# Two mixture-of-experts layers on one core: order of the down projection and the transposes in a TensorE round

## The chip, the core and the metric

One core of one Trainium2 chip runs the whole program: TensorE (PE; its weight loads are shown apart as PEld), VectorE (DVE), ScalarE (ACT), GpSimd (POOL) and the SyncE queue (SP), with 16 DMA engines. The metric is device time in microseconds (us) of one execution. All tensors are float32.

## What is computed

The input x has 2048 tokens of width 256. Four residual steps follow each other: multi-head attention over a context, a mixture of experts, attention over the context with a mask, and a second mixture of experts. The two mixtures are what matters here. Cut to that:

```
layer 0: probs = softmax(xt @ gate.T); the top 2 of 16 experts, with their probabilities as weights
  h = silu(xt @ W1.T + B1) * (xt @ W3.T + B3)          # 176 wide, SwiGLU product
  y += weight * (h @ W2.T + B2)
layer 1: scores = sigmoid(x @ gate); the top 6 of 32 experts, weights normed to sum 1
  act = silu(x @ wg) * (x @ wu)                        # 96 wide
  routed += weight * (act @ wd)
```

Each layer has a shared expert too, which the kernel does within the attention stages.

## The kernel before

The program runs in stages with a barrier between them: setup, `attend_heads`, `experts` of layer 0, `attend_masked`, `experts` of layer 1, `finish`. The attention stages route each token: a row with the normed token is written to the lists of its experts in HBM. A table in SBUF (`tab`) then tells for every tile of 128 rows which expert it is of and where its rows stand.

An expert stage (`experts`, from line 1016) goes over these tiles: 48 in layer 0, 128 in layer 1. For a tile t

- SP loads its 128 rows (line 1045) and its places and weights (line 1049) into one of 16 buffers. In the first rounds it also writes zeros behind each list (line 1060).
- TensorE transposes the rows in two halves (`turn_rows`, line 1083), ScalarE copies the result to SBUF (`keep_rowsT`, line 1130).
- TensorE multiplies by the gate and up weights of the expert (`gate_up`, line 1090), two accumulating matmuls of 352 columns in layer 0 and 192 in layer 1.
- In layer 0 VectorE adds the bias (line 1169). ScalarE takes SiLU of the gate half (line 1140), VectorE multiplies it by the other half (`hidden`, line 1175). This is the SwiGLU product.
- TensorE transposes the product (`turn_hidden`, line 1097; two halves of 88 columns in layer 0, one of 96 in layer 1), VectorE copies the result to SBUF (`keep_hiddenT`, line 1180).
- TensorE multiplies that by the down weights (`down`, line 1104; two accumulating matmuls in layer 0, one in layer 1).
- The result is scaled by the token's weight, on ScalarE in layer 0 (line 1147) and on VectorE in layer 1 (line 1187), and POOL sends it to HBM with an indirect DMA (line 1217).

The order of the work is written out by hand: each engine goes through rounds, and `step` of the engine says what one round does for which tile. In round t TensorE does the rows of tile t, the product's transpose of tile t-3, down of tile t-4, and gate and up of tile t-1. VectorE does in round t the copy of tile t-3, in layer 1 the scaling of tile t-4, in layer 0 the bias of tile t-1, and the product of tile t-1. ScalarE does the copy of the rows of tile t, in layer 0 the scaling of tile t-4, and SiLU of tile t-1. All buffers between the engines are double, and each hand-over is a semaphore: the product's transpose waits for the product (and for the copy of the tile before the last, whose PSUM bank it takes over), down waits for the copy (and for the scaling of the tile before the last).

The experts' numbers are only known at run time. So `pipeline` (line 81) runs rounds in blocks, the first and last written out and the ones between in a hardware loop of 16 rounds, and ahead of each block the engine that needs expert numbers loads a block of them from `tab` into registers (`table_values`, line 104; TENSOR_LOAD of line 107 in the profile): SP and TensorE in both layers, VectorE in layer 0 for its bias. TensorE's blocks begin in layer 0 at rounds 0, 16, 20 and 36, in layer 1 at rounds 0, 16, 20, 36, 52, 68, 84, 100 and 116. A matmul with an expert's weights is preceded by a register operation of TensorE's sequencer that sets the address (FUSED_REGOPS in the profile, ISA in the order; PEldq and PEq mark the sequencer).

Of the kernel before, what the change touches and what calls it, by code (L numbers as in the profile page):

```python
# [63 lines left out]
def exists(tile, count):  # L64

    return not isinstance(tile, int) or 0 <= tile < count


def wait_reuse(eng, sem, tile, lag, each=1):

    if not isinstance(tile, int) or tile - lag >= 0:
        eng.wait_ge(sem, (tile - lag + 1) * each)
# [8 lines left out]
def pipeline(eng, step, tiles, unroll, lead, lag, load=None):  # L81

    first = unroll + lag
    rounds = (tiles - lead - first) // unroll

    def peeled(start, stop):
        for i0 in range(start, stop, unroll):  # L90
            count = min(unroll, stop - i0)
            values = load(i0, count) if load else None
            for i in range(i0, i0 + count):
                step(i // unroll, i % unroll, *([values[i - i0:]] if load else []))

    peeled(-lead, first)
    with eng.Fori(1, 1 + rounds) as u:
        values = load(u * unroll + lag, unroll) if load else None
        for j in range(unroll):
            step(u, j + lag, *([values[j:]] if load else []))  # L100
    peeled(first + rounds * unroll, tiles + lag)


def table_values(nc, m, engine, row, first, count, most):

    at = first + TAB_PAD
    return nc.values_load_multi_w_load_instructions(
        m.tab[0:1, row, bass.ds(at, count)], engines=[engine], min_val=0, max_val=most,
        skip_runtime_bounds_check_because="the tables' entries are clamped where they are made, and zero beside them")[1]
# [115 lines left out]
def weights_count(l):  # L225

    return 16 * (2 * NT + l.bias)
# [345 lines left out]
def tile_of(u, j, by, unroll=2):  # L573

    uu, jj = shifted(u, j, by, unroll)
    return uu * unroll + jj, jj, uu
# [439 lines left out]
def experts(nc, m, l):  # L1016

    ctx = ExitStack()
    with ctx:
# [6 lines left out]
        f, fc, kc, n = l.f, l.fchunk, l.f // l.fchunk, l.tiles  # L1026
# [12 lines left out]
        with nc.Block() as block:  # L1039
# [35 lines left out]
            @block.tensor  # L1075
            def _(pe):
                mm = nc.tensor.matmul

                def turn_rows(t, k, r):
                    pe.wait_ge(s_in[k], (r + 1) * 16)  # L1080
                    wait_reuse(pe, s_xT, t, 2)
                    for c in range(DC):
                        last = nc.tensor.transpose(xT_ps[k % 2][:, c * P:(c + 1) * P], rows[:, k, c * P:(c + 1) * P], m.ident[:, :])  # L1083
                    last.then_inc(s_xT_ps, 1)

                def gate_up(t, k, e):
                    pe.wait_ge(s_xT, t + 1)
                    wait_reuse(pe, s_hid, t, 2)
                    for c in range(DC):
                        last = mm(gu_ps[k % 2][:, 0:2 * f], xT[:, k % 2, c, :], m.w_in[:, c, bass.ds(e * (2 * f), 2 * f)], start=(c == 0), stop=(c == DC - 1))  # L1090
                    last.then_inc(s_gu_ps, 1)

                def turn_hidden(t, k):
                    pe.wait_ge(s_hid, t + 1)
                    wait_reuse(pe, s_hT, t, 2)
                    for c in range(kc):
                        last = nc.tensor.transpose(hT_ps[k % 2][0:fc, c * P:(c + 1) * P], hid[:, k % 2, c * fc:(c + 1) * fc], m.ident[:, :])  # L1097
                    last.then_inc(s_hT_ps, 1)

                def down(t, k, e):  # L1100
                    pe.wait_ge(s_hT, t + 1)
                    wait_reuse(pe, s_y, t, 2)
                    for c in range(kc):
                        last = mm(y_ps[k % 2][:, 0:D], hT[:, k % 2, c, :], w_out[:, c, bass.ds(e * D, D)], start=(c == 0), stop=(c == kc - 1))  # L1104
                    last.then_inc(s_y_ps, 1)

                def step(u, j, e):
                    t, k, r = tile_of(u, j, 0, RING)
                    p1, q1, _r = tile_of(u, j, -1, RING)
                    p3, q3, _r = tile_of(u, j, -3, RING)  # L1110
                    p4, q4, _r = tile_of(u, j, -4, RING)
                    if exists(t, n):
                        turn_rows(t, k, r)
                    if exists(p3, n):
                        turn_hidden(p3, q3)
                    if exists(p4, n):
                        down(p4, q4, e[0])
                    if exists(p1, n):
                        gate_up(p1, q1, e[3])

                pe.wait_ge(m.sem_weights[l.n], weights_count(l))
                pipeline(pe, step, n, RING, 0, 4,
                         lambda i, count: table_values(nc, m, mybir.EngineType.PE, 0, i - 4, count + 4, l.experts - 1))

# [514 lines left out]
```

## Time and profile before

| | us |
|---|---|
| median of 3 runs | 794.91 |
| lowest, highest | 788.53, 797.46 |
| the profiled execution, device time | 792.95 |
| its span from first to last instruction | 791.1 |
| PE busy in the span | 597.2 (75%) |
| DVE busy | 439.0 (55%) |
| POOL busy | 362.3 (46%) |
| ACT busy | 309.8 (39%) |

The profile is of one execution. Times on the time line run from the first instruction. A row of the time line merges instructions of one line that follow each other: start, the time that they took, engine, line, what was written and read, how many, and in brackets how long the engine had been idle and what ended it. The ends of matmuls are modelled, so a matmul's length is longer than the distance to the next one; distances between starts say how fast TensorE goes. The granted clock is a share of TensorE's full speed of 2.4 GHz.

### The profile page before, as it was taken

The page shows a single profiled execution, that of the slowest core. Times are in us where ns is not written, and L with a number is a line of the kernel's source. Part 1 is how long each engine was busy: PE and PEld are TensorE (multiplying, and loading weights), DVE is VectorE, ACT ScalarE, POOL GpSimd, SP SyncE. Part 2 cuts the span into 40 slices and gives each one's busy share as a digit, 9 for nine tenths or more (in the row PEclk, how much of TensorE's full clock was granted, in tenths as well). Part 3 has the DMA queues.
Part 4 walks back from the last instruction along what each step waited for, and adds up shares of the span by engine and source line. Part 5 has one row for each costly group of instructions (what it writes and reads, how often), then busy time and mean ns, then how long its engine had stood idle before and what let it go on. Part 6 is the DMA issues. An engine that isn't in the chain of part 4 may idle for free. (4 is left out here: it accounts for less than half of the span.)

```text
span 791.1 us, 16343 instructions
## 1 busy us (share of the span) xinstructions
PE 597.2 (75%) x3754; PEld 505.4 (64%) x3755; DVE 439.0 (55%) x1609; ACT 309.8 (39%) x948; POOL 362.3 (46%) x411
## 2 busy tenths in 40 slices
PE   1799999975599898917878766538779999999200
PEld 1588888865377676715766655437668888898100
DVE  3477777753244443436668665205446666666298
ACT  2677777732244343414344342113233333444000
POOL 4133444340033333422877787505446666666640
PEclk9899999996699999965789898659999999999655
DMA  6644444410475321025766673237766666343397
GB/s 149 185 113 119 121 129 116 173 39 23 101 191 139 94 68 25 29 84 146 259 211 218 226 244 121 105 88 219 210 191 180 184 184 188 88 122 87 109 355 305
DMA packets 104741, 117.44 MB, mean 148 GB/s; under 512 B 41501, under 2 KB 90460, under 8 KB 104546
## 3 DMA queue, kind: packets, MB, share of 16 engines
q1 hardware_dynamic: 87490, 76.95, 35.0%
q0 software_dynamic: 14592, 37.30, 13.1%
q10 hardware_dynamic: 2592, 2.41, 0.9%
q8 instruction: 28, 0.46, 0.3%
q14 instruction: 39, 0.32, 0.1%
HBM read 69.29 MB, written 53.58 MB: 155 GB/s over the span
## 5 line engine op out<-in xcount | busy, mean ns | idle before, releaser
L1217 POOL DMA_INDIRECT results<-moe_y,moe_place_and_weight x176 | 172.5, 980 | 213.4 <-ACT moe_y L1147 107.0
L1090 PE MATMUL bank<-w_in,moe_rowsT 128*128 x704 | 173.7, 369 | 0.0
L514 POOL DMA_INDIRECT lists<-route_rows,route_slots x128 | 126.5, 988 | 91.0 <-DVE route_slots L496 60.6
L1090 PEld LDWEIGHTS bank<-w_in,moe_rowsT 128*128 128x128 f32 x704 | 129.5, 194 | 20.3 <-issue 1.2
L1104 PE MATMUL banks<-w_out,moe_hiddenT 96*128 (+1 forms) x448 | 129.1, 388 | 6.0 <-DVE moe_hiddenT L1180 5.9
L1083 PE MATMUL bank<-ident,moe_rows 128*128 128x128 f32 x352 | 70.8, 284 | 40.1 <-DMA moe_rows<-lists 33.7
L1130 ACT ACTIVATE moe_rowsT<-bank 128x256 f32<-128x256 f32 x176 | 66.8, 380 | 58.8 <-PE bank L1083 58.2
L1083 PEld LDWEIGHTS bank<-ident,moe_rows 128*128 128x128 f32 x352 | 48.5, 144 | 63.0 <-DMA moe_rows<-lists 37.0
L1104 PEld LDWEIGHTS banks<-w_out,moe_hiddenT 96*128 96x128 f32 (+1 forms) x448 | 71.9, 192 | 12.2 <-issue 8.5
L1175 DVE TENSOR_TENSOR moe_hidden<-bank,moe_silu 128x96 f32<-128x96 f32 x128 | 33.0, 258 | 76.6 <-ACT moe_silu L1140 73.3
L1140 ACT ACTIVATE moe_silu<-bank 128x96 f32<-128x96 f32 x128 | 32.1, 251 | 106.4 <-PE bank L1090 106.4
L1180 DVE COPY moe_hiddenT<-bank 96x128 f32<-96x128 f32 (+1 forms) x176 | 55.5, 315 | 25.8 <-PE bank L1097 16.8
L1187 DVE TENSOR_SCALAR moe_y<-banks,moe_place_and_weight 128x256 f32<-128x256 f32 x128 | 61.9, 484 | 10.3 <-PE banks L1104 6.8
L1097 PE MATMUL bank<-ident,moe_hidden 128*96 128x128 f32 (+1 forms) x224 | 53.6, 274 | 0.5 <-DVE moe_hidden L1175 0.4
L1169 DVE TENSOR_TENSOR moe_gate_up<-bank,bias_in 128x352 f32<-128x352 f32 x48 | 25.1, 524 | 51.3 <-PE bank L1090 51.2
L369 POOL TENSOR_TENSOR norm_rstd<-norm_var_eps,mhalf 128x2 f32<-128x2 f32 x37 | 26.4, 715 | 51.1 <-DVE norm_var_eps L359 50.7
L697 PE MATMUL banks<-route_hT,sw_in 128*128 128x128 f32 (+1 forms) x384 | 48.4, 285 | 1.6 <-DVE x_all L915 1.6
L697 PEld LDWEIGHTS banks<-route_hT,sw_in 128*128 128x128 f32 (+1 forms) x384 | 45.4, 189 | 1.8 <-issue 1.8
L1140 ACT ACTIVATE moe_silu<-moe_gate_up 128x176 f32<-128x176 f32 x48 | 16.8, 349 | 72.1 <-DVE moe_gate_up L1169 70.7
L1331 PEld LDWEIGHTS banks<-route_hT,sw_in 128*96 128x96 f32 x256 | 38.2, 201 | 1.8
L1331 PE MATMUL banks<-route_hT,sw_in 128*96 128x128 f32 x256 | 39.2, 319 | 0.0
L1403 ACT ACTIVATE masked_shared_tanh<-banks 96x256 f32<-96x256 f32 x16 | 6.1, 380 | 77.9 <-PE banks L1331 77.9
(175 smaller groups left out, 1038.2 us busy)
## 6 DMA issues: line engine op xcount, KB each, us to landing
moe_rows<-lists SPq DMA_DIRECT2D x176, 128.0 KB
finish_results<-results SPq DMA_DIRECT2D x16, 768.0 KB
w_in<-in_wgu SPq DMA_DIRECT2D x16, 384.0 KB, 4.0
w_in<-in_w SPq DMA_DIRECT2D x16, 352.0 KB
lists<-zrow SPq DMA_DIRECT2D x32, 160.0 KB
masked_results<-results SPq DMA_DIRECT2D x16, 256.0 KB
w_out<-in_wd SPq DMA_DIRECT2D x16, 192.0 KB, 4.8
w_out<-in_w SPq DMA_DIRECT2D x16, 176.0 KB
```

The source lines that it names most:

```text
L514: pool.indirect_dma_start(m.lists[r.l.n][:, :], bass.IndirectOffsetOnAxis(ap=r.slot[:, t % 2, k:k + 1], axis=0), r.pay[:, t % ROWS, :], No ...
L697: last = mm(bank[0:fs, c * P:(c + 1) * P], m.sw_in[0][:, d, half * l.fs + f0:half * l.fs + f0 + fs], r.hT[:, t % 2, d, :], start=(d == 0), ...
L1083: last = nc.tensor.transpose(xT_ps[k % 2][:, c * P:(c + 1) * P], rows[:, k, c * P:(c + 1) * P], m.ident[:, :])
L1090: last = mm(gu_ps[k % 2][:, 0:2 * f], xT[:, k % 2, c, :], m.w_in[:, c, bass.ds(e * (2 * f), 2 * f)], start=(c == 0), stop=(c == DC - 1))
L1097: last = nc.tensor.transpose(hT_ps[k % 2][0:fc, c * P:(c + 1) * P], hid[:, k % 2, c * fc:(c + 1) * fc], m.ident[:, :])
L1104: last = mm(y_ps[k % 2][:, 0:D], hT[:, k % 2, c, :], w_out[:, c, bass.ds(e * D, D)], start=(c == 0), stop=(c == kc - 1))
L1130: nc.scalar.activation(xT[:, k % 2, :, :], xT_ps[k % 2][:, 0:D].rearrange("p (c n) -> p c n", c=DC), ACT.Copy).then_inc(s_xT, 1)
L1140: nc.scalar.activation(sil[:, k % 2, :], src, ACT.Silu).then_inc(s_sil, 1)
L1180: v.tensor_copy(hT[:, k % 2, :, :], hT_ps[k % 2][0:fc, 0:kc * P].rearrange("p (c n) -> p c n", c=kc)).then_inc(s_hT, 1)
L1187: v.tensor_scalar(y[:, k, :], y_ps[k % 2][:, 0:D], at[:, k, 1:2], None, ALU.mult).then_inc(s_y, 1)
L1217: pool.indirect_dma_start(m.res[l.n][:, :], bass.IndirectOffsetOnAxis(ap=at[:, k, 0:1].bitcast(U32), axis=0), y[:, k, :], None, bounds_che ...
L1331: last = mm(part[:, c, :], m.sw_in[1][:, d, first:first + fs], r.hT[:, t % 2, d, :], start=(d == 0), stop=(d == DC - 1))
```

## The change

In TensorE's round the two calls for the down projection of tile t-4 move ahead of the two for the transposes of the product of tile t-3. The other engines' rounds stay.

```
                     if exists(t, n):
                         turn_rows(t, k, r)
+                    if exists(p4, n):
+                        down(p4, q4, e[0])
                     if exists(p3, n):
                         turn_hidden(p3, q3)
-                    if exists(p4, n):
-                        down(p4, q4, e[0])
                     if exists(p1, n):
                         gate_up(p1, q1, e[3])
```

TensorE's instructions in layer 1, the last round of the hardware loop up to the load of the next block's expert numbers, before:

```order
L1083 MATMUL bank1<-ident,moe1_rows 128x128 x2
L1097 MATMUL bank4<-ident,moe1_hidden 96x128
L1104 ISA
L1104 MATMUL banks6_7<-w_out,moe1_hiddenT 128x256
L1087 REGISTER_ALU
L1090 ISA
L1090 MATMUL bank2<-w_in,moe1_rowsT 128x192
L1090 ISA
L1090 MATMUL bank2<-w_in,moe1_rowsT 128x192
L97 REGISTER_ALU
L97 COMPARE_AND_BRANCH
L107 TENSOR_LOAD tab
```

The same place after the change:

```order
L1083 MATMUL bank1<-ident,moe1_rows 128x128 x2
L1104 ISA
L1104 MATMUL banks6_7<-w_out,moe1_hiddenT 128x256
L1097 MATMUL bank4<-ident,moe1_hidden 96x128
L1087 REGISTER_ALU
L1090 ISA
L1090 MATMUL bank2<-w_in,moe1_rowsT 128x192
L1090 ISA
L1090 MATMUL bank2<-w_in,moe1_rowsT 128x192
L97 REGISTER_ALU
L97 COMPARE_AND_BRANCH
L107 TENSOR_LOAD tab
```

The matmul of line 1097 (the product's transpose) has moved behind the two rows of line 1104 (down and the register operation that sets its address); all else stands where it stood.

The end of layer 0, TensorE's last instructions of the stage, before; one pair of line 1104 is a half of a tile's down projection:

```order
L1097 MATMUL bank5<-ident,moe0_hidden 88x128 x2
L1104 ISA
L1104 MATMUL banks6_7<-w_out,moe0_hiddenT 128x256
L1104 ISA
L1104 MATMUL banks6_7<-w_out,moe0_hiddenT 128x256
L1104 ISA
L1104 MATMUL banks6_7<-w_out,moe0_hiddenT 128x256
L1104 ISA
L1104 MATMUL banks6_7<-w_out,moe0_hiddenT 128x256
```

And after:

```order
L1104 ISA
L1104 MATMUL banks6_7<-w_out,moe0_hiddenT 128x256
L1104 ISA
L1104 MATMUL banks6_7<-w_out,moe0_hiddenT 128x256
L1097 MATMUL bank5<-ident,moe0_hidden 88x128 x2
L1104 ISA
L1104 MATMUL banks6_7<-w_out,moe0_hiddenT 128x256
L1104 ISA
L1104 MATMUL banks6_7<-w_out,moe0_hiddenT 128x256
```

The transposes of the last tile (47) stood ahead of both downs, those of tiles 46 and 47; now they stand between them.

## Rows read from the trace of the kernel before

**Rows 1.** Stage table, TensorE: stretch, length, busy (instructions), granted clock, DMA share, GB/s.

```profile
204.00:342.20 138.20, 124.63 (x576) 0.96 0.36 94
590.00:732.00 142.00, 136.60 (x856) 1.00 0.55 147
304.30:307.80 3.50, 3.42 (x7) 0.51 0.00 0
```

**Rows 2.** TensorE's waits, 590 to 720 us: total, times, longest.

```profile
PE bank L1083 <- issue: 5.4, 6, 1.1
```

**Rows 3.** Time line, TensorE, a steady round of layer 1.

```profile
645.75 0.38 PE L1083 MATMUL bank<-ident,moe_rows 128*128 128x128 f32 x2
645.97 0.27 PE L1097 MATMUL bank<-ident,moe_hidden 128*96 128x128 f32 x1
646.08 0.60 PE L1104 MATMUL banks<-w_out,moe_hiddenT 96*128 x2
646.52 0.81 PE L1090 MATMUL bank<-w_in,moe_rowsT 128*128 x4
647.17 0.38 PE L1083 MATMUL bank<-ident,moe_rows 128*128 128x128 f32 x2
```

**Rows 4.** Time line, VectorE, the same round: product, copy, scaling.

```profile
646.32 0.26 DVE L1175 TENSOR_TENSOR moe_hidden<-bank,moe_silu 128x96 f32<-128x96 f32 x1 [0.36 <-ACT moe_silu L1140]
646.49 0.28 DVE L1180 COPY moe_hiddenT<-bank 96x128 f32<-96x128 f32 x1
646.72 0.49 DVE L1187 TENSOR_SCALAR moe_y<-banks,moe_place_and_weight 128x256 f32<-128x256 f32 x1
```

**Rows 5.** Time line, TensorE, the round behind a stop of layer 1.

```profile
644.04 0.43 PE L1083 MATMUL bank<-ident,moe_rows 128*128 128x128 f32 x2 [0.93 <-issue]
644.31 0.27 PE L1097 MATMUL bank<-ident,moe_hidden 128*96 128x128 f32 x1
...
645.10 0.81 PE L1090 MATMUL bank<-w_in,moe_rowsT 128*128 x4
```

**Rows 6.** Time line, VectorE, the copies just ahead of and behind that stop.

```profile
640.87 0.28 DVE L1180 COPY moe_hiddenT<-bank 96x128 f32<-96x128 f32 x1
...
644.62 0.29 DVE L1180 COPY moe_hiddenT<-bank 96x128 f32<-96x128 f32 x1 [0.93 <-PE bank L1097]
```

**Rows 7.** Sequencer rows of lines 1104 and 107: ns min/median/max, first and last start.

```profile
L1104 PEldq FUSED_REGOPS  x1: 46/46/46, 641.2 to 641.2; - x1
...
L107 PEldq TENSOR_LOAD <-tab x1: 1505/1505/1505, 642.3 to 642.3; - x1
```

**Rows 8.** TensorE's waits, 523 to 590 us.

```profile
PE bank L1083 <- DMA moe_rows<-lists: 24.8, 12, 13.8
```

**Rows 9.** VectorE's waits in the expert stage of layer 0.

```profile
DVE moe_hiddenT L1180 <- issue: 8.8, 3, 4.0
```

**Rows 10.** Time line, VectorE and TensorE, a stop of layer 0.

```profile
260.92 0.42 DVE L1180 COPY moe_hiddenT<-bank 88x256 f32<-88x256 f32 x1 [3.95 <-issue]
...
261.48 1.13 PE L1104 MATMUL banks<-w_out,moe_hiddenT 88*128 x4 [3.02 <-DVE moe_hiddenT L1180]
```

**Rows 11.** Time line, all engines, the end of layer 0's expert stage.

```profile
337.40 1.99 PE L1104 MATMUL banks<-w_out,moe_hiddenT 88*128 x8
337.44 0.42 DVE L1180 COPY moe_hiddenT<-bank 88x256 f32<-88x256 f32 x1 [0.18 <-PE bank L1097]
...
338.56 0.47 ACT L1147 ACTIVATE moe_y<-banks,moe_place_and_weight 128x256 f32<-128x256 f32 x1 [1.47 <-PE banks L1104]
339.43 0.47 ACT L1147 ACTIVATE moe_y<-banks,moe_place_and_weight 128x256 f32<-128x256 f32 x1 [0.39 <-PE banks L1104]
339.89 0.98 POOL L1217 DMA_INDIRECT results<-moe_y,moe_place_and_weight  x1 [0.96 <-ACT moe_y L1147]
341.18 0.98 POOL L1217 DMA_INDIRECT results<-moe_y,moe_place_and_weight  x1 [0.31 <-issue]
```

**Rows 12.** Time line, VectorE and POOL, the end of layer 1's expert stage.

```profile
735.79 1.07 DVE L1187 TENSOR_SCALAR moe_y<-banks,moe_place_and_weight 128x256 f32<-128x256 f32 x2 [0.28 <-PE banks L1104]
...
739.92 0.98 POOL L1217 DMA_INDIRECT results<-moe_y,moe_place_and_weight  x1 [0.30 <-DMA results<-moe_y,moe_place_and_weight]
```

More of the change, by code:

```diff
@@ L1113, in step @@
                         turn_rows(t, k, r)
+                    if exists(p4, n):
+                        down(p4, q4, e[0])
                     if exists(p3, n):
                         turn_hidden(p3, q3)
-                    if exists(p4, n):
-                        down(p4, q4, e[0])
                     if exists(p1, n):
```

## The prediction

> **What bounds the kernel now.** I read the stage table first, then the waits, then single rounds on the time line. The change touches the expert stages of layer 0 (204 to 342 us) and layer 1 (523 to 741 us). TensorE is the busy engine in both: 124.6 of 138.2 us in layer 0, and 136.6 of 142.0 us in layer 1 from 590 us on [rows 1]. What it lacks there the waits put down to one cause, six stops of 5.4 us in all, "issue": TensorE's own sequencer [rows 2]. So I ask what the move does to TensorE's sequence, and only then who waits for it.
>
> A steady round of layer 1 takes 1.42 us (645.75 to 647.17): two transposes of rows 0.22, one of the product and then down 0.55 (0.11 and 0.44), gate and up 0.65 [rows 3]. Nothing holds it up. A round of layer 0 is built alike, with two transposes of the product (0.22).
>
> **The change part by part.** Nothing is added or removed. In each round the transpose of tile t-3's product moves behind the down projection of tile t-4, so TensorE's streaming time stays. Transposes right ahead of gate stand already in the fill of layer 0, without a gap; I take 0 for the new neighbours.
>
> *A steady round of layer 1.* VectorE copies the transposed product, and down of the next round needs the copy. Now: transpose at 645.97, copy 646.49 to 646.77, held by VectorE's product before it; down comes one round later, at 646.08 plus 1.42 = 647.50 [rows 3, 4]. After: down at 645.97, the transpose 0.44 later at 646.41. Where VectorE is free, a copy starts 0.31 behind its transpose (644.31 to 644.62), so at 646.72; it ends at 647.00, 0.23 later than now [rows 4 to 6]. The next down is then due at 647.39, its weights one transpose earlier, at 647.28. The sequencer takes down up right behind the copy (a copy ends at 641.15, down's register operation stands at 641.2), and its weights about 0.1 after that: 647.14 [rows 6, 7]. Cover 0.14 us, thin, but there. VectorE has room: product, copy and scaling are 0.26, 0.28 and 0.49 of a round of 1.42, so 0.39 free against the 0.23 [rows 4]. I take 0 per round. Bounds: below 0, since TensorE streams without a gap; above 0.29, what the round behind a stop takes more, in which the sequencer feeds TensorE late (644.04 to 645.75 is 1.71 us) [rows 3, 5].
>
> *The scaled result* of layer 1 follows the copy on VectorE, so POOL sends 0.23 later, once, not per round: +0.2 us. Bounds 0 and 0.4.
>
> *The stops of layer 1.* Every 16 tiles the sequencer loads a block of expert numbers, 1.505 us, here from 642.3 [rows 7]; TensorE runs out of work and stands 0.93 us before the rows of 644.04 [rows 5]. The load starts 1.1 us behind down's register operation at 641.2, and that right behind the copy (640.87 plus 0.28) [rows 6, 7]. So the copy, off the path inside a round, sets when the load starts. After: the copy ends 0.23 later; and the wait and issue of the product's transpose, which were through before the sequencer came to wait for the copy, now stand behind it. Some eight steps fill the 1.1 us, so about 0.12 more. Load and rows come 0.35 later. Given back: behind the load, transpose and down take 0.79 (644.31 to 645.10) against 0.55 in a steady round [rows 3, 5]; with the long down first, issuing the transpose hides under it, some 0.10. Net +0.25 a stop, the middle of two estimates. Six count [rows 2]. Those before 590 us I drop: there TensorE waits for rows, 24.8 us in 12 waits, and the delay goes into that [rows 8]. 6 x 0.25 = +1.5 us. Bounds: -0.6 (only the 0.10 given back) and 7 x 0.35 = +2.5.
>
> By a rule of the Trainium skill (TensorE: Matmul & The Clock Gate, section Architectural detail) TensorE's queue is 64 deep and weight loads are pulled ahead in it. By that a sequencer far ahead would reach the load early whatever the copy does. The trace differs: the load stands behind an operation that waits for the copy, and the measurement decides; the first rival below is what the rule would make of it.
>
> *The stops of layer 0.* There VectorE loads such a block itself, ahead of a copy: three times, 8.8 us in all, the longest 4.0 [rows 9]. TensorE does the product's transposes meanwhile, then stands 3.02 us until the copy is there (260.92 plus 0.42) and down starts at 261.48 [rows 10]. After: down still starts at 261.48, and the transposes, 0.22, follow it ahead of gate. 3 x 0.22 = +0.7 us. Bounds 0 and 0.7. In a steady round of layer 0 the later transpose has a whole gate, longer than layer 1's, before the next down: 0.
>
> The clock goes with such stops: from 304.3 to 307.8 us, behind the third, the granted clock is 0.51 (1.2 GHz), with TensorE 3.42 us busy; half of that, 1.7 us, is the lower clock [rows 1]. The stop of 258 us, as long, lost nothing. Both idle spells grow by 0.22; which one loses the clock after the change is open, 1.7 us either way.
>
> The Trainium skill (the same page, section What's actually happening) says that the clock's sampling runs free of the kernel's start. The trace agrees: of two like stops one lost the clock.
>
> *The tail of layer 0.* The last tile's transposes and copy (337.44 to 337.86) now hide under the down of the tile before, which starts at 337.40; two downs are 0.87 apart, as their scalings at 338.56 and 339.43 [rows 11]. After: down of tile 46 from 337.40 to 338.27, transposes, copy 0.42 behind their start (0.11 for the first, 0.31 for the second) at 338.69 to 339.11, down of tile 47 at 339.25 in place of 338.27: 1.0 later. Its scaling ends at 340.9 in place of 339.90. POOL sent tile 46 0.86 behind its scaling (339.03 to 339.89), so tile 47 goes at 341.76, now 341.18 [rows 11]. +0.6 us; bounds 0 and 1.0. All that follows waits for that send. The tail of layer 1 costs nothing: the last scaling starts at 735.79 (two in one row, 1.07 us) and ends at 736.86, the last send starts at 739.92 with POOL sending without pause; less 0.86, over 2 us of cover [rows 12].
>
> **Sum.** 1.5 + 0.2 + 0.7 + 0.6 = +3.0 us. On the profiled execution's own 792.95 us (span 791.1 and 1.85 around it) that is 795.9, 0.4% more. The median of the three runs shown is 794.91; they spread from 788.53 to 797.46.
>
> **Rivals.**
> - *Nothing at layer 1's stops.* If the sequencer gets past the wait earlier than I read it, only layer 0 and POOL's 0.2 count: +1.5, 794.4. For it: gate and up, 0.65 us, are still to stream when the load starts. Against: the fixed 1.1 us. The Trainium skill's rule on the queue (TensorE: Matmul & The Clock Gate) is this case.
> - *The copy comes late in every round* (slower). Place: down in layer 1, with its 0.14 us of cover. It decides once the chain from the transpose to down's weights, 0.73 us, takes more than 0.87. For it: every link of VectorE's round moves too. Price: each 0.1 us over, on the some 95 rounds of the 142 us from 590 us on, is 9.5; with the 3.0 that is 805.4, and 823 at the upper bound. Against: each link is read off a row.
> - *The low clock goes* (not slower). The third stop of layer 0 keeps 2.4 GHz: -1.7, 794.2; with the first rival 792.7. For it: its twin kept it. Against: both spells get longer, which speaks rather for a second loss, 797.6.
>
> **How the numbers follow.** Forecast, with the clock lost once or twice: 0.58; nothing at the stops: 0.18; copy late: 0.12; clock kept: 0.12. Faster by over 1%, below 785.0, needs a gain that no row shows: 0.03. Slower by over 1%, above 800.9, is most of the late copy: 0.11. Within 1%, about what a measurement of this kernel can tell from no change: 0.86. The range 790 to 803 takes in the rivals' 792.7 and 794.4, the upper bounds of the four terms (2.5, 0.4, 0.7, 1.0) with a second loss of clock, 799.3, the cheap end of the late copy, and part of the runs' own spread.
>
> **What would show it.** Right: rounds of 1.42 us in layer 1 with the copy about 0.23 later; the six stops' idle time up from 5.4 to between 7 and 7.5 us; behind layer 0's stops down, transposes, gate; its last send 0.6 us further behind its last rows. Wrong: TensorE waiting for the copy within layer 1's rounds, or stops as long as before.

## The result and the profile after

| | before | after |
|---|---|---|
| median, us (22 runs of each) | 796.62 | 800.62 |
| lowest, highest | 788.53, 802.38 | 796.29, 810.93 |

The ratio is 1.0058, with a 95% interval from 1.0036 to 1.0080: of 796.62 us that is +4.6, from +2.9 to +6.4. The forecast was +3.0. Executions in a slower state, two of these 22 of the changed kernel among them, are left out of the ratios here and below but not of the medians. The rows here come from a second run of the changed kernel (span 800.1 us), called "the changed kernel" below; the first profiled execution (span 809.2 us) is named where it is meant. Its layer 0 runs from 211 to 348 us, layer 1 from 531 to 749 us.

The stage table of the changed kernel, TensorE's columns as in [rows 1] (the other engines behind): the two stages, then 3.5 us behind each of the two long stops of layer 0, then 3.5 us of layer 1.

```profile
208.00:346.20 138.20, 126.01 (x574) 91.38 (x575) 58.30 (x144) 49.39 (x144) 45.28 (x46) 0.95 0.36 94
598.00:740.00 142.00, 134.13 (x839) 118.82 (x839) 87.44 (x280) 56.05 (x186) 89.21 (x92) 1.00 0.53 145
265.40:268.90 3.50, 3.37 (x11) 2.25 (x12) 1.18 (x3) 1.09 (x3) 0.88 (x1) 0.74 0.31 75
310.40:313.90 3.50, 3.46 (x10) 2.39 (x11) 1.09 (x3) 1.10 (x3) 0.97 (x1) 0.65 0.00 0
594.50:598.00 3.50, 3.50 (x14) 3.01 (x13) 1.26 (x5) 0.90 (x3) 0.98 (x1) 0.54 0.45 106
```

In layer 1 TensorE is busy for 134.1 of 142 us; it was 136.6 [rows 1]. The waits say what it lacks. TensorE's waits of the changed kernel, 598 to 728 us (total, times, longest):

```profile
PE bank L1083 <- issue: 7.9, 6, 1.7
```

The same six stops, 7.9 us in place of 5.4 [rows 2], and nothing else: no wait for the copy in the rounds. One such stop, with a steady round ahead of it and the round behind it, on the time line of TensorE:

```profile
647.08 0.38 PE L1083 MATMUL bank<-ident,moe_rows 128*128 128x128 f32 x2
647.29 0.60 PE L1104 MATMUL banks<-w_out,moe_hiddenT 96*128 x2
647.73 0.27 PE L1097 MATMUL bank<-ident,moe_hidden 128*96 128x128 f32 x1
647.84 0.81 PE L1090 MATMUL bank<-w_in,moe_rowsT 128*128 x4
648.49 0.38 PE L1083 MATMUL bank<-ident,moe_rows 128*128 128x128 f32 x2
...
651.62 0.43 PE L1083 MATMUL bank<-ident,moe_rows 128*128 128x128 f32 x2 [1.55 <-issue]
...
653.25 0.38 PE L1083 MATMUL bank<-ident,moe_rows 128*128 128x128 f32 x2
```

VectorE's copies and scaling in the same rounds:

```profile
648.04 0.29 DVE L1180 COPY moe_hiddenT<-bank 96x128 f32<-96x128 f32 x1
648.25 0.47 DVE L1187 TENSOR_SCALAR moe_y<-banks,moe_place_and_weight 128x256 f32<-128x256 f32 x1
...
652.77 0.29 DVE L1180 COPY moe_hiddenT<-bank 96x128 f32<-96x128 f32 x1 [2.13 <-PE bank L1097]
```

And TensorE's sequencer rows of lines 1104 and 107 there (ns min/median/max, first and last start):

```profile
L1104 PEldq FUSED_REGOPS  x1: 46/46/46, 648.4 to 648.4; - x1
...
L107 PEldq TENSOR_LOAD <-tab x1: 1800/1800/1800, 649.6 to 649.6; - x1
```

For the distances one more row of TensorE's time line before is needed, the rows of the round that ends in the stop of [rows 5]:

```profile
641.54 0.38 PE L1083 MATMUL bank<-ident,moe_rows 128*128 128x128 f32 x2
```

How to read these together. A steady round goes from 647.08 to 648.49, 1.41 us, as before [rows 3]. The copy that the last round's down waits for ends at 648.33, 0.16 ahead of that round's rows (648.49); before, it ended at 641.15 [rows 6], 0.39 ahead of the rows of 641.54. So it is 0.23 later. Down's register operation still stands right behind it (648.4), and the load of the expert numbers some 1.2 us behind that (649.6). From the rows ahead of the stop to those behind it there are 3.13 us (648.49 to 651.62); before, 2.50 (641.54 to 644.04). The two loads differ in length, 1.800 against 1.505 [rows 7]; without them the stop costs 1.33 against 1.00. The round behind is 1.63 (651.62 to 653.25) against 1.71 [rows 3, 5].

The same subtraction at the six stops gives 1.01, 1.00, 1.00, 1.00, 0.99 and 0.65 before and 1.35, 1.33, 1.33, 1.33, 1.33 and 0.98 after. That is +0.33 at every one. The round behind gives back 0.07 to 0.08 at the first five and 0.01 at the last, so +0.25 a stop is left at most of them, 1.6 us over the six.

The second long stop of layer 0 and the end of that stage, on the time line of VectorE, TensorE, ScalarE and POOL in the changed kernel; these answer to [rows 10] and [rows 11]:

```profile
264.97 0.42 DVE L1180 COPY moe_hiddenT<-bank 88x256 f32<-88x256 f32 x1 [3.87 <-issue]
265.53 1.13 PE L1104 MATMUL banks<-w_out,moe_hiddenT 88*128 x4 [3.15 <-DVE moe_hiddenT L1180]
...
345.11 0.42 DVE L1180 COPY moe_hiddenT<-bank 88x256 f32<-88x256 f32 x1 [1.52 <-PE bank L1097]
345.67 1.13 PE L1104 MATMUL banks<-w_out,moe_hiddenT 88*128 x4 [0.60 <-DVE moe_hiddenT L1180]
...
346.83 0.47 ACT L1147 ACTIVATE moe_y<-banks,moe_place_and_weight 128x256 f32<-128x256 f32 x1 [1.47 <-PE banks L1104]
348.16 0.98 POOL L1217 DMA_INDIRECT results<-moe_y,moe_place_and_weight  x1 [0.96 <-ACT moe_y L1147]
```

TensorE stands 3.15 us at the stop, before 3.02. VectorE loads its expert numbers ahead of that copy, and the load itself was shorter, 4.00 us in place of 4.08. At the end TensorE waits 0.60 for the last copy, which hid before; from the rows of tile 47 (336.90) to its send there are 11.26 us, before 10.60 (330.58 to 341.18).

### The profile page after: what moved, and what is told of

The parts are those of the page before. It is cut to its first block and busy times, and to the rows that moved or that the text cites. A ratio compares the mean times of both kernels' runs of the same rounds, so it can differ in the third digit from the quotient of the medians.

```text
span 809.2 us, 16343 instructions
## 1 busy us (share of the span) xinstructions
PE 613.0 (76%) x3754; PEld 507.4 (63%) x3755; DVE 439.5 (54%) x1609; ACT 304.9 (38%) x948; POOL 362.0 (45%) x411
## 5 line engine op out<-in xcount | busy, mean ns | idle before, releaser
L1090 PE MATMUL bank<-w_in,moe_rowsT 128*128 x704 | 178.5, 378 | 0.0
L1104 PE MATMUL banks<-w_out,moe_hiddenT 96*128 (+1 forms) x448 | 132.0, 394 | 8.9 <-DVE moe_hiddenT L1180 8.8
L1090 PEld LDWEIGHTS bank<-w_in,moe_rowsT 128*128 128x128 f32 x704 | 120.0, 201 | 23.7 <-issue 3.5
L697 PE MATMUL banks<-route_hT,sw_in 128*128 128x128 f32 (+1 forms) x384 | 51.3, 295 | 1.6 <-DVE x_all L915 1.6
L697 PEld LDWEIGHTS banks<-route_hT,sw_in 128*128 128x128 f32 (+1 forms) x384 | 48.1, 198 | 1.8 <-issue 1.8
L1140 ACT ACTIVATE moe_silu<-moe_gate_up 128x176 f32<-128x176 f32 x48 | 16.8, 350 | 81.0 <-DVE moe_gate_up L1169 81.0
L1331 PEld LDWEIGHTS banks<-route_hT,sw_in 128*96 128x96 f32 x256 | 40.2, 210 | 2.3
```

The costliest lines, as they stand in the source:

```text
L697: last = mm(bank[0:fs, c * P:(c + 1) * P], m.sw_in[0][:, d, half * l.fs + f0:half * l.fs + f0 + fs], r.hT[:, t % 2, d, :], start=(d == 0), ...
L1140: nc.scalar.activation(sil[:, k % 2, :], src, ACT.Silu).then_inc(s_sil, 1)
L1331: last = mm(part[:, c, :], m.sw_in[1][:, d, first:first + fs], r.hT[:, t % 2, d, :], start=(d == 0), stop=(d == DC - 1))
```

## The experiments

The theory: the change costs at the stops of layer 1, as the copy ends later and one more wait and issue stand ahead of the load, and beside that only at the stops and the tail of layer 0. Rivals: the cost is in every round; or it is all in layer 0, with its clock. In the kernels below that set `late`, the lines behind TensorE's round are three further down (the copy is at 1183).

**The changed kernel again.** No edit.

> The changed kernel once more, for a second trace of it. Theory A (the cost sits at the stops of TensorE's sequencer for expert numbers, at the copy that layer 0 waits for and in layer 0's tail): the six stops of layer 1 from 590 us on again begin 1.24 us behind a copy instead of 1.13, idle time there 7 to 8 us instead of 5.4, and rounds between stops within 0.01 us of before; +3 to +5 us on the kernel before. Rival B (each round of layer 1 got longer): rounds of 1.45 us or more between stops.

Measured: 801.89 us, ratio 1.0061, interval 1.0031 to 1.0091. Its rows stand above.

**The new order in one layer only.** For layer 0 alone, and with `l.n == 1` for layer 1 alone:

```
+ late = l.n == 0
+ if exists(p3, n) and not late: turn_hidden(p3, q3)
  if exists(p4, n): down(p4, q4, e[0])
+ if exists(p3, n) and late: turn_hidden(p3, q3)
```

> Down ahead of the product's transposes in layer 0 only; layer 1 as before. Theory A: +1.3 us (three waits for the copy at 0.22 each and 0.6 in the tail), and up to 1.7 more or less by the clock behind these waits: +0 to +3. Rival B (the rounds of layer 1): 0. Layer 1's stops as before, 5.4 us.

> Down ahead of the product's transpose in layer 1 only. Theory A: +1.7 us (six stops at 0.25 and POOL's 0.2), and more where a longer stop costs the clock, 1 to 2 us each time: +1.7 to +4. Rival B: all of the change's cost, +4.6, with rounds between stops longer by 0.03 or more.

Measured: layer 0 alone 797.91 us, 1.0012 (0.9980 to 1.0045); layer 1 alone 797.54 us, 1.0008 (0.9978 to 1.0037). Neither is told from no change by its time. The two ratios add up to +0.0020 where the whole change had +0.0061 on the same chip; intervals of this width allow that, and whether the halves cost more together than apart was not settled. TensorE's waits in layer 1, 590 to 728 us, with the new order in layer 0 alone:

```profile
PE bank L1083 <- issue: 5.5, 6, 1.1
...
```

and in layer 1 alone:

```profile
PE bank L1083 <- issue: 8.5, 6, 2.1
...
```

The longer stops go with layer 1's order alone. The last send of layer 0 goes 11.72 us behind its last rows with the new order there and 10.60 with the old. Of the 11.72, about half a microsecond is the clock: in this execution the granted clock was 0.57 in the 3.5 us behind TensorE's last wait (344.9 us), and the last down took 1.58 us in place of the 1.13 shown above for the changed kernel. The stops of layer 0 in this kernel are read in the next section.

**The new order in layer 1, but not in the last two rounds ahead of a stop.** The same edit with another condition:

```
+ late = l.n == 1 and j % 16 not in (2, 3)
```

> Layer 1 alone as in the run with layer 1 only, but the last two rounds ahead of each stop in the hardware loop keep the old order, so that copy and sequencer come to the load as before; some 7 of 8 rounds have the new order. Theory A: load again 1.13 us behind the copy, the stops' idle time 5.4 us or 0.6 less, time -0.6 to +0.4 us on before. Rival B: seven eighths of the cost of the run with layer 1 only.

Measured: 796.30 us, 0.9976 (0.9944 to 1.0008). TensorE's waits, 590 to 728 us:

```profile
PE bank L1083 <- issue: 5.6, 6, 1.2
...
```

A stop on TensorE's time line, and the load that belongs to it:

```profile
644.41 0.38 PE L1083 MATMUL bank<-ident,moe_rows 128*128 128x128 f32 x2
...
647.03 0.43 PE L1083 MATMUL bank<-ident,moe_rows 128*128 128x128 f32 x2 [1.05 <-issue]
...
```
```profile
L107 PEldq TENSOR_LOAD <-tab x1: 1613/1613/1613, 645.1 to 645.1; - x1
```

2.62 less 1.61 is 1.01: the stop is back at what it was, with 14 of 16 rounds in the new order. So it is not the order of a round that costs, but that of the last ones ahead of a load; the trace shows this, not the time. The interval lies wholly under that of the changed kernel on the same chip, but part of that gap is layer 0, which has its old order here, and it overlaps that of the new order in layer 1 alone (0.9978 to 1.0037).

**Only the last round ahead of a stop in the old order** (one execution, no interval). `late = l.n == 1 and j % 16 != 3`: the transpose's wait and issue stand again ahead of the wait for the copy, but the copy itself comes from a round of the new order, so late.

> Layer 1 in the changed order except for the one round ahead of each stop, where the product's transpose is issued ahead of down again; the copy that this round waits for still comes from a round in the changed order, so it stays late. Theory A splits the 0.33 us that a stop got longer: the late copy (0.22) stays, the transpose's own issue (0.11) goes. So the load 1.13 us behind the copy, and the stop's round, less the load's own length, 1.22 us, between the 1.00 of before and the 1.33 of the change. If the issue were all of it, 1.00; if the copy were all of it, 1.33.

Measured: 793.24 us in one execution, which says nothing on the time. A stop on TensorE's time line, and its load:

```profile
640.63 0.38 PE L1083 MATMUL bank<-ident,moe_rows 128*128 128x128 f32 x2
640.85 0.27 PE L1097 MATMUL bank<-ident,moe_hidden 128*96 128x128 f32 x1
...
643.64 0.43 PE L1083 MATMUL bank<-ident,moe_rows 128*128 128x128 f32 x2 [1.44 <-issue]
```
```profile
L107 PEldq TENSOR_LOAD <-tab x1: 1771/1771/1771, 641.6 to 641.6; - x1
```

3.01 less 1.77 is 1.24, as at four of the six stops (1.26 at the first, 0.85 at the last). It lies between the 1.00 of before and the 1.33 of the changed kernel, so the late copy is 0.24 of the 0.33 and the transpose's wait and issue ahead of the load 0.09. The kernels nearest to this one, with layer 0 in its old order too, give nearly the same split: 1.01 with the last two rounds in the old order, 1.24 here, and 1.36 with all of layer 1 in the new order (646.28 to 650.01, 3.728 unrounded, less the load's 2.364; both are shown further down). By these the late copy is 0.23 and the wait and issue 0.12.

**No loads of expert numbers, in the old and in the new order.** TensorE and VectorE get constants in place of the registers, so every tile is multiplied by the weights and biases of expert 0.

```
- lambda i, count: table_values(nc, m, mybir.EngineType.PE, 0, i - 4, count + 4, l.experts - 1))
+ lambda i, count: [0] * (count + 4))
- lambda i, count: table_values(nc, m, mybir.EngineType.DVE, 0, i - 1, count, l.experts - 1))
+ lambda i, count: [0] * count)
```

> The order of before, without the loads of expert numbers on TensorE and VectorE: every tile takes the weights (and bias) of expert 0, so the results leave out the experts' own weights; everything else stays. No stop is left on TensorE or VectorE. Both theories: 10 to 16 us faster than before (six or seven stops of 1.1 to 1.2 us in layer 1 with 0.3 of slow feeding behind each, two of 3 us and the clock in layer 0).

> The same without loads, in the changed order, to compare with the old order without loads. Theory A: the change's cost goes with the stops; left are layer 0's tail (0.6), POOL's 0.2 and at most 0.3 for rounds longer by 0.0025: +0.8 to +1.2 us on the run with the old order. Rival B: the whole cost stays, +4 to +5 us.

Measured: 777.78 us in the old order, 0.9752 (0.9712 to 0.9792), and 777.01 in the new one, 0.9764 (0.9722 to 0.9806). By the ratio the loads were worth 19.7 us in the old order, more than the 10 to 16 expected. Stage table, 600 to 700 us, old order:

```profile
600.00:700.00 100.00, 100.00 (x639) 94.64 (x638) 66.00 (x214) 42.79 (x142) 69.12 (x72) 1.00 0.59 159
```

and new order:

```profile
600.00:700.00 100.00, 100.00 (x638) 90.09 (x637) 66.53 (x213) 42.69 (x142) 69.31 (x71) 1.00 0.60 160
```

TensorE is busy all the time in both and gets through as many instructions, though in the new order down follows its copy closely. The rounds pay next to nothing: from the rows of tile 32 to those of tile 116, 84 rounds, layer 1 takes 120.49 us in the old order and 120.66 in the new one, 0.002 a round. Without the stops the two orders differ by 0.0012 of the time, 1.0 us, less than these intervals tell apart (the medians stand the other way round). The traces do show the tail of layer 0: 10.41 us from last rows to last send in the old order, 11.14 in the new one.

**Gate and up ahead of down.** The experiments so far say that an earlier copy and a wait that comes last in the round should shorten the stops. So TensorE's round becomes rows, product's transpose, gate and up, down, in both layers; in layer 1 VectorE does the product ahead of the scaling:

```
  turn_rows(t, k, r); turn_hidden(p3, q3)
- if exists(p4, n): down(p4, q4, e[0])
  if exists(p1, n): gate_up(p1, q1, e[3])
+ if exists(p4, n): down(p4, q4, e[0])
  # VectorE, layer 1
- scale(p4, q4, r4)
  hidden(p1, q1)
+ scale(p4, q4, r4)
```

> The opposite move, to see whether less work behind the wait for the copy shortens the stops: TensorE's round is rows, product's transpose, gate and up, and down last; in layer 1 VectorE does the product ahead of the scaling. Theory A: behind down's register operation only the loop's own steps are left, so the load follows the copy by 0.5 to 0.8 us instead of 1.13, each of the six stops of layer 1 gets 0.3 to 0.6 us shorter (2 to 3.5 us in all), and layer 0's waits for the copy are partly filled by the gate matmuls (1.2 us each, twice): 3 to 7 us faster than before. Rival B (rounds themselves cost, each order with its own length): rounds between stops differ from 1.41 us, and the time goes with them.

Measured: 787.93 us, 0.9882 (0.9839 to 0.9925), faster than both kernels: by the ratio 9.4 us under before, at least 6.0, and more than the 3 to 7 expected. A stop of layer 1 on TensorE's time line, and one of layer 0:

```profile
304.61 1.13 PE L1104 MATMUL banks<-w_out,moe_hiddenT 88*128 x4 [1.16 <-DVE moe_hiddenT L1180]
...
636.51 0.38 PE L1083 MATMUL bank<-ident,moe_rows 128*128 128x128 f32 x2
...
637.49 0.60 PE L1104 MATMUL banks<-w_out,moe_hiddenT 96*128 x2
638.55 0.43 PE L1083 MATMUL bank<-ident,moe_rows 128*128 128x128 f32 x2 [0.46 <-issue]
```

The copy of that round on VectorE's time line, and the load on TensorE's sequencer:

```profile
635.80 0.28 DVE L1180 COPY moe_hiddenT<-bank 96x128 f32<-96x128 f32 x1
```
```profile
L107 PEldq TENSOR_LOAD <-tab x1: 1382/1382/1382, 636.9 to 636.9; - x1
```

The load starts some 0.85 behind the copy's end (636.08) and is under way before the last down streams. The stop is 2.04 us, 0.66 without the load, against 1.00 before. Of these 0.34, 0.28 is that the load follows the copy by 0.85 in place of 1.13, with less of the round left behind the wait, and some 0.05 that the copy ends earlier (0.43 ahead of the round's rows in place of 0.39); the round behind takes 0.06 more (638.55 to 640.33 is 1.78). What TensorE's order and what VectorE's is worth in layer 1 was not tried apart. In layer 0 TensorE does gate and up during VectorE's load and then waits 1.21 and 1.16 us in place of 3.02 and 2.83, and the clock stays up behind both stops (stage table, 3.5 us behind each):

```profile
263.30:266.80 3.50, 3.45 (x16) 2.73 (x17) 2.64 (x7) 1.72 (x5) 0.96 (x1) 1.00 0.31 75
304.50:308.00 3.50, 3.39 (x16) 2.73 (x17) 2.66 (x7) 1.72 (x5) 0.90 (x1) 1.00 0.10 36
```

From the rows of tile 0 to those of tile 47, layer 0 takes 118.0 us against 123.7, and the 84 rounds of layer 1 from tile 32 to tile 116 take 124.45 against 126.77. Layer 0's 5.7 us are one pair of executions and hold some 1.7 us of clock, which before lost behind its third stop.

## Why the prediction held, and where it did not

The forecast, +3.0 us within 1%, is at the lower edge of the measured interval (+2.9 to +6.4): the range held, and the middle value was low. By its steps:

- *Steady rounds at 0*: held but for 0.002 us a round, some 0.2 over the rounds of layer 1. Rounds of 1.41 to 1.42 us, no wait for the copy, and without loads TensorE busy 100.00 of 100 us in the new order. The rival of the late copy is out, though the cover was as thin as forecast: in the changed kernel as a whole VectorE's copy waits for the transpose 119 times, in all 55.7 us, where it was 18 times and 16.8. On an engine with room that costs nothing.
- *Layer 1's stops at 0.25 each*: held, in size and in cause. The copy is 0.23 later, as forecast; it is worth 0.23 to 0.24 of a stop, and the wait and issue of the transpose 0.09 to 0.12 (forecast 0.12); given back 0.08 (forecast 0.10). The rival by which the load would not depend on the copy is out: the stop goes up, and back when two rounds are put back. By the Trainium skill (TensorE: Matmul & The Clock Gate, section Architectural detail) the queue lets weight loads be pulled ahead; here the register load keeps its 1.1 to 1.2 us behind the copy in both orders (at the last of the six stops 0.9 to 1.0), so the measurement decides against reading it as a sequencer that runs ahead of a semaphore.
- *Idle time of the six stops, "7 to 7.5 us"*: it is 7.9, because the loads themselves took longer, 9.71 us in all where before 9.21. No step had that.
- *POOL's last send at 0.2*: held. From the rows of tile 127 to the last send 8.74 us, before 8.55.
- *Tail of layer 0 at 0.6*: held, 0.66; 0.7 between the two kernels without loads.
- *Layer 0's stops at 3 x 0.22*: held, once the length of VectorE's own loads, which the working took as fixed, is taken out. The rows for it stand below this list. At the second stop the round grew from 5.77 to 5.89 us; less the load, from 1.69 to 1.90. At the first it went from 2.86 (247.54 to 250.40) to 2.96 (250.95 to 253.91); less the load, from 1.60 to 1.82. At the third TensorE's wait grew from 2.83 to 3.10, with a load 0.05 longer. That is 0.21 to 0.22 each time.
- *The clock behind layer 0's stops, left open at 1.7 us*: rightly open. The old order lost it at one of the two long stops in two profiled executions (before, and the kernel with the old order in the last round) and at both in two others (layer 1 alone, and not near stops); the new order at both in two and at one in another. The rows of the changed kernel above show 0.74 and 0.65 behind the two. So few executions do not show whether the order decides it; the mean clocks further down speak to it.

The rows of layer 0's second stop, in before and then in the kernel with the new order in layer 0 alone, which both kept the clock there. Of the three lengths of VectorE's loads the first is that of the first stop and the last that of the second:

```profile
257.86 0.38 PE L1083 MATMUL bank<-ident,moe_rows 128*128 128x128 f32 x2
...
263.63 0.38 PE L1083 MATMUL bank<-ident,moe_rows 128*128 128x128 f32 x2
...
L107 DVEq TENSOR_LOAD <-tab x4: 1258/3824/4081, 201.4 to 299.9; - x4
```
```profile
261.38 0.38 PE L1083 MATMUL bank<-ident,moe_rows 128*128 128x128 f32 x2
...
267.27 0.38 PE L1083 MATMUL bank<-ident,moe_rows 128*128 128x128 f32 x2
...
L107 DVEq TENSOR_LOAD <-tab x4: 1140/3845/3993, 204.3 to 303.6; - x4
```

These steps as measured add up to 1.6 + 0.2 + 0.2 + 0.66 + 0.66 = 3.3 us (layer 1's stops, its rounds, POOL, layer 0's tail and its stops). The rest of the measured 4.6, some 1.3 us, is within the interval's half width. What the executions show of it speaks for the clock, which the prediction left open in layer 0 and did not name for layer 1 and for the tail. The mean granted clock of an execution was 0.879 over the 35 of before on the chip where the changed kernel ran again, and 0.875 over its twelve; among those 35 a clock lower by 0.010 went with 4.9 us more (a straight line through them), so 0.004 lower goes with some 2 us. With the new order in layer 0 alone the mean was 0.876, in layer 1 alone 0.880, so the lower clock goes with layer 0's new order, as far as means over twelve can tell. No run held the clock fixed, so the cause of the rest is argued and not shown.

Two things at layer 1's stops may add to it. The loads were longer, by 0.5 us in all in the changed kernel and by 1.0 in the kernel with the new order in layer 1 alone. And in that kernel the clock fell at one stop, the third of the six (time line of TensorE, then the stage table):

```profile
646.28 0.38 PE L1083 MATMUL bank<-ident,moe_rows 128*128 128x128 f32 x2
...
650.01 0.43 PE L1083 MATMUL bank<-ident,moe_rows 128*128 128x128 f32 x2 [2.15 <-issue]
652.57 0.64 PE L1083 MATMUL bank<-ident,moe_rows 128*128 128x128 f32 x2
654.70 0.38 PE L1083 MATMUL bank<-ident,moe_rows 128*128 128x128 f32 x2
```
```profile
649.00:652.50 3.50, 2.49 (x9) 2.11 (x10) 0.75 (x2) 0.38 (x1) 0.76 (x1) 0.73 0.76 195
```

The two rounds behind it took 2.56 and 2.13 us in place of 1.63 and 1.42, together 1.6 more. In the first profiled execution of the changed kernel it fell at two of the six stops, behind idle spells of 2.00 and 1.68 us:

```profile
632.00:635.50 3.50, 2.55 (x10) 2.15 (x11) 0.75 (x2) 0.38 (x1) 0.85 (x1) 0.74 0.73 191
683.00:686.50 3.50, 2.73 (x12) 2.40 (x13) 0.78 (x3) 0.63 (x2) 0.98 (x1) 0.77 0.60 162
```

That is three of the eighteen stops of the new order in three traces; at the eighteen of the old order, of before and of the kernels with the old order in layer 1 or near its stops, it stayed up. Against a loss in most executions: the kernel with the new order in layer 1 alone is slower by 0.6 us only by its ratio, at most 2.9, though its profiled execution took 801.72 us.

Of the changed kernel's profiled span (800.1 against 791.1) little can be read: 4.1 of the 9 us lie ahead of the first rows of layer 0 (at 206.89 before, 211.04 in the changed kernel), where nothing was changed, and part of the rest is the clock behind other waits, as at 594.5 to 598 us above (0.54), where TensorE had stood for rows.

## What to carry to other kernels

An operation that is off the path inside a round can set the start of the next block. Before reordering an engine's instructions, look at what its sequencer does at a block's end (here a load of registers) and which semaphore wait stands last ahead of it. Make the data of that wait early, and leave little of the round behind the wait. The change did the opposite on both counts. With gate and up ahead of down little of the round is left behind the wait in layer 1, and in layer 0 TensorE has work while VectorE loads; the stops of both layers got shorter. In the rounds that streamed without a gap a new order of the same instructions gained nothing here, so look for the gain where the stream stops.

## What the runs showed of the hardware

The load of 20 expert numbers into TensorE's registers does not have one length. At the six stops of layer 1 it took 1.36 to 1.62 us before, 1.36 to 1.91 in the changed kernel and 1.36 to 1.44 with gate and up ahead of down; at the stop of 650.01 above it took longest:

```profile
L107 PEldq TENSOR_LOAD <-tab x1: 2364/2364/2364, 647.3 to 647.3; - x1
```

The length goes straight into the stop: in the changed kernel 1.33 us are left beside loads of 1.36 to 1.91. What sets it was not tried.

The granted clock stood at 1.00 behind all six idle spells at layer 1's stops in the changed kernel, of up to 1.7 us, and fell behind one of 2.15 in the kernel with the new order in layer 1 alone and behind those of 1.68 and 2.00 in the changed kernel's first profiled execution. In layer 0 it fell behind some spells of about 3 us and not behind others in either order (3.02 us kept it before, 3.15 us lost it in the changed kernel and kept it with the new order in layer 0 alone). The Trainium skill (TensorE: Matmul & The Clock Gate, section What's actually happening) says that the clock's sampling runs free of the kernel's start; that like spells end differently agrees with it.
